# A three-layer interaction network on one core: a new order for the opening of the kernel

### Which function is being tuned?

```python
BATCH, FIELD, EMB = 512, 32, 64            # as drawn: x0 is (512, 32, 64)
def _cin_layer(W, b, xk, x0):              # W1 (64,32,32), W2 and W3 (64,64,32)
    return jnp.einsum('ohm,bhd,bmd->bod', W, xk, x0) + b[None, :, None]
h1 = _cin_layer(W1, b1, x0, x0)
h2 = _cin_layer(W2, b2, h1, x0)
h3 = _cin_layer(W3, b3, h2, x0)
pooled = jnp.concatenate([h1, h2, h3], axis=1).sum(axis=2)
y = pooled @ W_out + b_out
```

### What does the change do?

v is made with 32 equal columns for each field instead of one, in PSUM as 32-wide groups. q's two halves share the four banks of `acc` (in the order 1, 0, 3, 2 for the lower half), so that `sums` is free for chunk 0's rolls between v and q. ScalarE's queue now loads four copies of chunk 0's x straight from DRAM into `x_rep` and then x's granule 0; W1, the rolls and the mix go to SyncE's queue, behind W2, and granule 1 is loaded after a second set of copies. VectorE makes the first product ahead of the copies of q; ScalarE squares DD ahead of q's weights and x later; GpSimd rounds AC. The first piece of `w_lo` is made ahead of the correction of `sym`, and the turns of the other three tiles stand inside chunk 0. Chunks 0 and 1 have a new order on TensorE. The diff, cut to its core:

```diff
@@ PSUM
-        g_psum_low = sums.rearrange("p a h (b c) -> p (a h) b c", c=SPAN)
+        WIDTH = FIELDS
+        v_psum = acc.rearrange("p (k a) (b c) -> p k (a b) c", k=2, c=WIDTH)
+        low_bank = (1, 0, 3, 2)
@@ SyncE
+            for some in (up, down):
+                sp.dma_start(v_w2[some, WIDE:WIDE + 1], W_out[UNITS:2 * UNITS, :]).then_inc(w2_col_in, 16)
             for half, some in enumerate((up, down)):
                 sp.dma_start(w2_sb[some, :], w2_dram[:, half * MM:(half + 1) * MM]).then_inc(w2_in[half], 16)
-            for some, landed in ((slice(0, FIELDS), first_x_in), (slice(FIELDS, P), x0_in)):
-                sp.dma_start(x_cols(0).rearrange("p (j d) -> p j d", d=EMB)[some], x_dram[0][some]).then_inc(landed, 16)
-            sp.wait_ge(first_x_in, 16)
-            rep(0, 0)
-            load_x(1, x_in)
+            sp.dma_start(rolls_f[:, 2 * P:], rolls_in[:, 2 * P:]).then_inc(first_rolls_in, 16)
+            sp.dma_start(w1_sb.rearrange("p r c -> p (r c)"), W1.rearrange("o h m -> o (h m)")).then_inc(w1_in, 16)
+            sp.dma_start(turns[:, MIX, :], turns_in[:, 0:P]).then_inc(mix_in, 16)
+            sp.dma_start(rolls_f[up, 0:2 * P], rolls_in[up, 0:2 * P]).then_inc(rolls_in_sb, 16)
             sp.wait_ge(x0_in, 16)
             sp.nop(nofuse=True)
             rep(0, 1)
+            load_x(1, x_in)
@@ GpSimd
             nc.gpsimd.tensor_copy(rows[down, FIELDS:WIDE, 0:WIDE], rows[down, 0:HALF, 0:WIDE]).then_inc(long_g, 1)
+            pool.wait_ge(ac_done, 1)
             pool.wait_ge(long_g, 1)
+            nc.gpsimd.tensor_copy(z_hi[:, 0, AC, :], z[:, 0, 0, :]).then_inc(ac_hi, 1)
             pool.wait_ge(sym_done, 6)
+            low_of(0, 0, AC)
             sq_low(0, 0)
-            pool.wait_ge(x_in, 16)
-            nc.gpsimd.tensor_copy(parts[:, 1, 0, :].bitcast(F32R), x_cols(1)).then_inc(x_hi_done, 1)
-            low_of(0, 0, AC)
             low_of(0, 0, AD)
-            x_low(1, 1)
@@ ScalarE
+            for k in range(QUADS):
+                act.dma_start(x_rep[FIELDS * k:FIELDS * (k + 1), 0, :].rearrange("p (j d) -> p j d", d=EMB),
+                              x_dram[0][0:FIELDS]).then_inc(rep_in[0], 16)
+            act.dma_start(x_cols(0).rearrange("p (j d) -> p j d", d=EMB), x_dram[0]).then_inc(x0_in, 16)
...
+            act.wait_ge(d_rolled, 1)
+            nc.scalar.activation(z_hi[:, 0, DD, :], flat(sums[:, DD, :, :]), ACT.Square).then_inc(dd_hi, 1)
...
-            square_full(0, 0)
             q_weights(0)
@@ VectorE
+            product(0, 0, 0, 0, AC, True)
             some = slice(UNITS + FIELDS, P)
...
             nc.vector.tensor_reduce(eight[:], sym[:, 8:16, :].rearrange("p s i -> p i s"), AX_X, ALU.add).then_inc(sym_done, 1)
+            dve.wait_ge(first_hi, 1)
+            nc.vector.tensor_tensor(w_lo[:, CC, :], acc[:, 3, 0:P], w_hi[:, CC, :].bitcast(F32), ALU.subtract).then_inc(first_ready, 1)
...
-            dve.wait_ge(cc_hi, 1)
-            product(0, 0, 0, 0, AC, True)
+            square_low(0, 0, CC)
+            dve.wait_ge(dd_hi, 1)
+            product(0, 0, 0, 0, AD, True)
             dve.wait_ge(rest_hi, 1)
             nc.vector.tensor_tensor(flat(w_lo[:, DD:, :]), acc[:, 2, P:], flat(w_hi[:, DD:, :]).bitcast(F32),
                                     ALU.subtract).then_inc(rest_ready, 1)
+            dve.wait_ge(x_in, 16)
+            nc.vector.tensor_copy(parts[:, 1, 0, :].bitcast(F32R), x_cols(1)).then_inc(x_hi_done, 1)
...
+                    if early:
+                        square_low(c, s, DD)
                     if more:
                         product(n, N, ng, ns, AC, early)
@@ TensorE
-                nc.tensor.matmul(acc[0:FIELDS, 0, m:m + 1], w3_v[up, m, :], w3_col[up, :], start=True, stop=True)
+                nc.tensor.matmul(v_psum[0:FIELDS, 0, m, :], w3_v[up, m, :], w3_col[up, :].to_broadcast((UNITS, WIDTH)),
+                                 start=True, stop=True)
...
+            pe.wait_ge(first_rolls_in, 16)
+            pe.wait_ge(rep_in[0], 16 * QUADS)
+            first_rolls(0)
             pe.wait_ge(w2_col_in, 32)
@@ TensorE, chunk 0
                         all_rounded(CC, True)
+                        turn_rest()
+                        all_rest(CC)
                         pe.wait_ge(rest_ready, 1)
                         all_rounded(DD)
                         all_rounded(AC)
-                        all_rest(CC)
+                        all_rest(AC)
+                        all_rest(DD)
                         pe.wait_ge(rep_in[1], 16 * QUADS)
-                        first_roll(1, CC)
+                        pe.wait_ge(cc_lo, 1)
+                        pe.wait_ge(dd_lo, 1)
+                        first_rolls(1)
                         turn_late()
-                        all_rest(AC)
                         all_rounded(AD)
-                        all_rest(DD)
-                        first_roll(1, DD)
@@ TensorE, chunk 1
+                        all_rounded(CC, True)
+                        all_rounded(AC)
+                        all_rest(CC)
+                        roll(c + 1, N, ng, CC, False)
+                        all_rounded(DD)
+                        all_rest(AC)
+                        all_rest(DD)
+                        roll(c + 1, N, ng, DD, False)
+                        all_rounded(AD)
+                        pe.wait_ge(stack_in[1], 16 * KINDS)
+                        lows(False)
+                        all_rest(AD)
```

More of the change, by code:

```diff
@@ L146, in build @@
         low_hi_done, low_ready = sem("low_hi_done"), sem("low_ready")
-        first_x_in, x0_in, x_in = sem("first_x_in"), sem("x0_in"), sem("x_in")
+        x0_in, x_in = sem("x0_in"), sem("x_in")
         x0_hi_done, x_hi_done, x_lo_done = sem("x0_hi_done"), sem("x_hi_done"), sem("x_lo_done")
@@ L193, in build @@
         idle = z_lo[:, 1, AD, 0:BANK]
+        x_dram = x.rearrange("(G j g) m d -> G (g m) j d", j=BJ, g=QUADS)
         block = ctx.enter_context(nc.Block())
@@ L197, in _ @@
         def _(sp):
-            x_dram = x.rearrange("(G j g) m d -> G (g m) j d", j=BJ, g=QUADS)
             def load_x(G, landed):
@@ L312, in _ @@
                 widen(rows_to, rows_from, more, slice(0, HALF))
-            pool.wait_ge(first_x_in, 16)
             pool.wait_ge(x0_in, 16)
@@ L398, in _ @@
                 some = slice(at, at + FIELDS)
[L399 to L403, removed]
+                nc.scalar.activation(v_w2[some, 0:FIELDS], v_psum[FIELDS:UNITS, 1, :, 0], ACT.Copy).then_inc(v_copied_low, 1)
+                nc.scalar.activation(v_w2[some, FIELDS:WIDE], v_psum[FIELDS:UNITS, 1, 0:HALF, 0], ACT.Copy).then_inc(v_copied_low, 1)
+            act.wait_ge(v_copied, 4)
+            act.wait_ge(v_copied_low, 4)
+            nc.scalar.activation(v_rep[:], v_w2[up, 0:FIELDS].unsqueeze(1).to_broadcast((UNITS, QUADS, FIELDS)), ACT.Copy
+                                 ).then_inc(v_whole, 1)
+            act.wait_ge(d_rolled, 1)
+            nc.scalar.activation(z_hi[:, 0, DD, :], flat(sums[:, DD, :, :]), ACT.Square).then_inc(dd_hi, 1)
             def q_weights(bank):
@@ L413, in q_weights @@
                                      ACT.Copy).then_inc(linear_done, 1)
-            square_full(0, 0)
             q_weights(0)
+            q_weights(1)
             act.wait_ge(mix_in, 16)
             nc.scalar.activation(turns[:, MIX_HALF, :], turns[:, MIX, :], ACT.Copy, scale=0.5).then_inc(half_ready, 1)
-            for bank in range(1, G_BANKS):
-                q_weights(bank)
-            act.wait_ge(c_rolled, 1)
+            q_weights(2)
+            q_weights(3)
+            act.wait_ge(ac_done, 1)
             nc.scalar.activation(z_hi[:, 0, CC, :], flat(sums[:, CC, :, :]), ACT.Square).then_inc(cc_hi, 1)
@@ L426, in _ @@
             nc.scalar.activation(w_hi[:, CC, :], acc[:, 3, 0:P], ACT.Copy).then_inc(first_hi, 1)
-            act.wait_ge(d_rolled, 1)
-            nc.scalar.activation(z_hi[:, 0, DD, :], flat(sums[:, DD, :, :]), ACT.Square).then_inc(dd_hi, 1)
-            act.wait_ge(ac_done, 1)
             nc.scalar.activation(flat(sums[:, CC, :, :]), flat(sums[:, CC, :, :]), ACT.Square).then_inc(cc_full, 1)
-            ac_high(0, 0, True)
+            act.wait_ge(x0_in, 16)
+            square_high(0, 0)
+            act.wait_ge(rest_turned, 1)
+            nc.scalar.activation(flat(w_hi[:, DD:, :]), acc[:, 2, P:], ACT.Copy).then_inc(rest_hi, 1)
+            square_full(0, 0)
             act.wait_ge(first_ready, 1)
             nc.scalar.activation(w_sq[:, CC, :], acc[:, 3, 0:P], ACT.Copy).then_inc(sq_copied, 1)
+            act.wait_ge(ad_done, 1)
+            nc.scalar.activation(flat(sums[:, DD, :, :]), flat(sums[:, DD, :, :]), ACT.Square).then_inc(dd_full, 1)
+            nc.scalar.activation(z_hi[:, 0, AD, :], z[:, 0, 1, :], ACT.Copy).then_inc(ad_hi, 1)
             act.wait_ge(rest_ready, 1)
@@ L442, in _ @@
                                  ).then_inc(low_done, 1)
[L443 to L446, removed]
```

(109 more changed lines are left out.)

### Where does the old version spend its time?

The page is one execution under the profiler, slowest core; times in us unless marked ns, Lnnn a source line. Parts: engine busy times, 40 slices in busy tenths (PEclk is TensorE's granted clock), DMA queues, the critical chain, the costliest instruction groups (busy, mean ns, idle before and its releaser), DMA issues.

```text
span 261.9 us, 4157 instructions
## 1 busy us (share of the span) xinstructions
PE 248.9 (95%) x1324; PEld 204.1 (78%) x1324; DVE 204.2 (78%) x222; ACT 214.6 (82%) x239; POOL 231.2 (88%) x129
## 2 busy tenths in 40 slices
PE   0798999999999999999999999999999999999995
PEld 0775778688888888888888888888888888888884
DVE  1067787689887888789987888788897888888892
ACT  0379898988799888998899888998899888788762
POOL 6368999999989998999989998999989998777880
PEclk9999999999999999999999999999999999999998
DMA  5988893789888978685768577785764576600000
GB/s 132 194 208 212 205 240 93 176 197 213 197 202 192 232 182 200 143 200 123 169 149 194 126 180 160 168 202 130 167 148 110 123 179 146 156 0 3 0 0 0
DMA packets 30431, 39.61 MB, mean 151 GB/s; under 512 B 21440, under 2 KB 21904, under 8 KB 30416
## 3 DMA queue, kind: packets, MB, share of 16 engines
q1 hardware_dynamic: 29424, 38.95, 64.8%
q10 hardware_dynamic: 768, 0.46, 0.8%
q0 software_dynamic: 224, 0.01, 0.1%
HBM read 5.85 MB, written 0.00 MB: 22 GB/s over the span
## 4 chain that ended last, share of the span: by engine, by line
PE 82%; POOL 3%; DVE 3%; ACT 2%; issue 1%; DMA 1%; DVEq 0%; SPq 0%; ACTq 0%
PE acc L730 21%; PE acc L731 21%; PE acc L734 20%; PE sums L626 10%; PE acc L725 5%; PE acc L724 5%; POOL z_lo L302 1%; DVE z L513 1%; ACT sums L379 1%; POOL parts L290 1%; DMA stack<-parts 1%; ACT z_hi L378 1%; DVE uv_sum L612 1%; DVE sym L546 0%; PE sums L660 0%
## 5 line engine op out<-in xcount | busy, mean ns | idle before, releaser
L302 POOL TENSOR_TENSOR z_lo<-z,z_hi 128x1024 fp32r<-128x1024 f32 x64 | 154.1, 2412 | 14.2 <-ACT z_hi L385 11.3
L518 DVE TENSOR_TENSOR z_lo<-sums,z_hi 128x1024 fp32r<-128x1024 f32 x64 | 78.0, 1219 | 32.6 <-ACT sums L379 32.6
L730 PE MATMUL acc<-z_hi,w_hi 128*128 128x512 f32 x256 | 99.8, 390 | 0.5 <-DVE w_lo L567 0.5
L731 PE MATMUL acc<-z_hi,w_lo 128*128 128x512 f32 x256 | 99.6, 389 | 0.0
L378 ACT ACTIVATE z_hi<-sums 128x1024 fp32r<-128x1024 f32 x62 | 63.7, 1028 | 26.6 <-DVE z L513 26.6
L513 DVE TENSOR_TENSOR z<-sums,x_rep 128x1024 f32<-128x1024 f32 x64 | 77.9, 1217 | 6.1 <-PE sums L626 4.0
L734 PE MATMUL acc<-z_lo,w_hi 128*128 128x512 f32 x256 | 79.1, 389 | 0.0
L379 ACT ACTIVATE sums<-sums 128x1024 f32<-128x1024 f32 x62 | 63.4, 1023 | 0.0
L730 PEld LDWEIGHTS acc<-z_hi,w_hi 128*128 128x128 f32 x256 | 48.0, 188 | 10.9 <-DVE w_lo L567 0.7
L731 PEld LDWEIGHTS acc<-z_hi,w_lo 128*128 128x128 f32 x256 | 48.1, 188 | 10.0
L734 PEld LDWEIGHTS acc<-z_lo,w_hi 128*128 128x128 f32 x256 | 48.0, 188 | 10.0
(11 more groups left out here) (95 smaller groups left out, 134.8 us busy)
## 6 DMA issues: line engine op xcount, KB each, us to landing
x_rep<-x_all SPq DMA_DIRECT2D x128, 128.0 KB, 2.3
stack<-parts SPq DMA_DIRECT2D x128, 128.0 KB, 2.3
x_all<-x SPq DMA_DIRECT2D x7, 512.0 KB, 4.0
x_all<-W SPq DMA_DIRECT2D x4, 256.0 KB, 6.6
x_all<-x SPq DMA_DIRECT2D x1, 384.0 KB, 9.1
z<-W ACTq DMA_DIRECT2D x1, 256.0 KB, 7.2
x_all<-x SPq DMA_DIRECT2D x1, 128.0 KB, 7.9
rolls_f<-rolls_in ACTq DMA_DIRECT2D x2, 64.0 KB, 7.5
```

What stands on the lines that cost most here:

```text
L302: nc.gpsimd.tensor_tensor(z_lo[:, s, t, :], z[:, s, t - AC, :], z_hi[:, s, t, :].bitcast(F32), ALU.subtract).then_inc(LO[t], 1)
L518: nc.vector.tensor_tensor(z_lo[:, s, t, :], flat(sums[:, t, :, :]), z_hi[:, s, t, :].bitcast(F32), ALU.subtract).then_inc(LO[t], 1)
L730: nc.tensor.matmul(out(h), w_hi[:, t, :], cut, start=start, stop=False)
L731: nc.tensor.matmul(out(h), w_lo[:, t, :], cut, start=False, stop=False)
```

### How fast was the old version?

| what | value |
| --- | --- |
| median of three runs | 263.71 us |
| profiled execution, its own time | 263.78 us |
| span of the profile | 261.9 us |
| TensorE matmul busy | 248.9 us (95%) |
| GpSimd busy | 231.2 us (88%) |
| ScalarE busy | 214.6 us (82%) |
| VectorE busy | 204.2 us (78%) |
| TensorE in the chain that ended last | 82% |

### What did the forecast say?

The prediction took the time to move only with TensorE's start of chunk 0's accumulation and its gaps afterwards. Terms of -0.3 + 2.0 - 1.0 summed to +0.7 us: 264.4 us, range 262.0 to 266.8.

### Did it help?

Slower: a run takes 3.9% more time than it did.

The kernel takes 274.73 us (median of four runs, 274.14 to 276.19) against 264.26 us before (median of four, 263.54 to 265.16), a ratio of 1.0393 with a 95% interval of 1.0349 to 1.0437: it is slower by some 10 us. The profiled execution took 276.19 us, the slowest of the four; its span is 274.4 us.

What follows compares the result with a forecast made beforehand.

Steps and rivals of the forecast that it cites:

- The sign: Whole kernel: +0.7 us; chances 0.27 faster by over 0.5%, 0.37 within 0.5%, 0.36 slower by over 0.5%.
- A start 0.3 us earlier: Opening: TensorE starts chunk 0's accumulation near 21.3 us instead of 21.61, -0.3 us in the sum.
- the change acts on the opening alone: Whole kernel: TensorE is never idle from about 56 us, so only chunk 0's start and later gaps move the time.
- the gain on the weights' path: Symmetric weights to first matmul: 2.2 us instead of 3.66 with the product moved out, a gain of about 1.5 us.
- How late the symmetric weights would be: Opening: x0 lands some 1.3 us later, W1 still before it; the symmetric weights move from 17.95 to about 19.1 us.
- What chunk 0 would lose: Chunk 0: VectorE's series makes TensorE wait about 1 us for weights and 1 us for DD's low part, +2.0 us.
- the other wait, for the rest of the weights: Chunk 0: its second weights are made under its matmuls, and TensorE waits about 1 us for them.
- What the later chunks would give back: Later chunks: they lose part of their old gaps, -1.0 us in the sum.

### Why was the prediction wrong?

The forecast was 0.7 us lost, with a range of 262.0 to 266.8 us, and the kernel lost about 10: 274.73 us against 264.26. The sign came out by luck, as the sum did not hold in any of its terms. A start 0.3 us earlier was forecast, and it came 3.8 us later; 2.0 us of waits in chunk 0 were forecast, and it was 5.7 us longer; 1.0 us was to come back in the later chunks, and chunks 1 and 2 took 2.0 us more. What held is that the change acts on the opening alone: from the end of chunk 2 to its last matmul TensorE took 211.6 us before and after.

**The main cause is two separate costs in the opening, by the medians 4.8 and 3.5 us.** The first is late loads: the new loads alone, put into the kernel before with all its orders, take 268.51 us against 263.69 on the same chip. The second is the split of x's second granule (the rounded part and the rest), moved from GpSimd to VectorE, where its subtraction meets one of GpSimd's: with the split put back on GpSimd the changed kernel takes 271.23 us. With the split and the old loads put back, and with the first rolls behind q again, the kernel is 1.05% above the kernel before instead of 3.93%.

**Where the gain on the weights' path was expected.** It was said that with the product out of the way TensorE would start 2.2 us after the symmetric weights instead of 3.66. That mechanism held: with only W1's load put early in the changed kernel it took 2.3 us. In the changed kernel itself it was 3.05 us, and the symmetric weights took 1.94 us instead of 1.09: GpSimd's new rounding of AC ran beside them from 22.35 to 23.86. With W1 early the two met for 0.2 us only, and the weights took 1.18.

**How late the symmetric weights would be.** This step failed. It was said that x0 would land 1.3 us later and that W1 would still land before it, which put the weights at 19.1 us (17.95 and 1.3 are 19.25). W1 did land before x0, at 15.4 us, but neither was on time. x0 landed at 16.2, 2.8 us later than before, which is the whole 2.6 us of half a megabyte that the forecast had halved. And W1, issued at 5.50 us behind W3, W2 and the rolls on its queue, took 9.86 us; its widening of 2.48 us stands ahead of the cast of x on GpSimd, which put the cast another 1.6 us late, at 17.84. The cast, the subtraction and the copy follow in order, and the weights started at 22.35, the first accumulation at 25.40 us instead of the predicted 21.3. A second path was missing in the forecast: the rolls of chunk 0 now stand ahead of q on TensorE and wait for loads too. In the changed kernel they began at 13.21, and the last copy of q ended at 20.70 instead of 17.41. With W1 loaded early it ended at 21.13, since the copies of x then landed at 13.56, and it was this, not x0, that held the weights until 21.24.

**What chunk 0 would lose.** The place was named, VectorE's series of x's two halves ahead of DD's low part, but it was given 1 us for DD and priced as if its operations ran alone. This step failed too: the subtraction of x took 3.30 us, and TensorE waited 2.51 (the other wait, for the rest of the weights, was put at 1 us and took 0.71). One added wait that lets GpSimd's next subtraction start only behind it made it 1.23 us and the kernel 2.3 us faster, 272.47 us. So the collision, not the work, was the larger term. The Trainium skill, page "SBUF — State Buffer", section "Who interferes with whom", says that a VectorE instruction with two SBUF inputs contends with a GpSimd instruction that reads SBUF, that the port pair which they share is an exclusive lock, and that the order of issue decides which of the two blocks. The trace agrees: GpSimd's subtraction began at 30.30 and ended at 32.72, VectorE's began at 30.51 and ended at 33.81, 1.1 us behind that end; GpSimd's next, from 32.68, then took 3.34 us instead of 2.38. Operations with one input in PSUM kept their 1.2 us beside GpSimd.

**What was not in the sum: TensorE's clock.** Before, chunk 0 ran at a granted clock of 1.00; after, at 0.79, in part at 1.2 GHz instead of 2.4. It fell when TensorE had waited 1.99 us for the symmetric weights and 0.63 us for `w_lo`, and again behind the wait of 2.51 us for DD's low part. A piece of a matmul took 0.43 us instead of 0.23, and the merged rolls of chunk 1, which take 1.14 us at full clock, took 2.09. Where the waits were short these falls did not come: with the added wait on GpSimd TensorE waited 0.44 us for DD's low part and the rolls took 1.14 us, and with W1 early it waited 0.55 us for the symmetric weights and chunk 0 began at 0.23 us a piece. But not every wait of that length brought a fall: with the loads and the first rolls as before TensorE waited 2.37 us for DD's low part, and the rolls behind it took 1.14 us.

**What the later chunks would give back.** It was said that they would lose 1 us of their old gaps. They took 2.0 us more instead: chunks 1 and 2 took 18.02 us against 16.05. By the traces, the rolls of chunk 1 now stand in one block behind DD's low part, 10.4 us after the start of chunk 0 (35.79 less 25.40) instead of 3.6 for the first pair (25.20 less 21.61), so chunk 1's products come later, and the stack of granule 1, for which TensorE waits 1.26 us instead of 0.65, comes later as well. All six profiles with the new order of chunks 0 and 1 show 18.0 to 18.6 us and the two with the old order 15.9 and 16.1, but no run changed this order alone, so it stays a reading of the traces.

### What carries over to other kernels?

Before a load is moved to another queue, write down what now stands ahead of it on that queue, which first consumer waits for it, and what stands behind that consumer on its engine; here W1, 256 KB, took 9.9 us from issue to landing behind W3, W2 and the rolls, and 5.6 us when it stood ahead of the copies of x on the other queue. When work moves from GpSimd to VectorE, price it by what runs on GpSimd at that moment if both of its inputs lie in SBUF. A gap on TensorE costs more than its length where the clock falls behind it, which a trace shows and the length of the gap alone did not tell here.

### What did the runs show of the hardware?

An added wait made a kernel faster: 272.47 us against 274.73, since one subtraction on VectorE and two on GpSimd, which took 1.23, 2.37 and 2.38 us one behind the other, took 3.30, 2.42 and 3.34 when they met. The blocked instruction is shown as busy for its whole wait: of the 4.5 us by which VectorE's busy time rose (204.2 to 208.7), 2.1 are the time by which this one subtraction was longer than alone and 0.85 that of the symmetric weights. W1's landing varied between executions with the same loads, 13.9 us in the profile with the split back on GpSimd and 15.4 in the changed kernel's, and the first accumulation moved with it by 1.4 us.
